# A new timetable for the strips of windowed attention: projections, Y, casts of keys and loads of x are moved, and the loop takes six strips a round

**Profiler page.** The page is one execution under the profiler, slowest core; times in us unless marked ns, Lnnn a source line. Parts: engine busy times, 40 slices in busy tenths (PEclk is TensorE's granted clock), DMA queues, the critical chain, the costliest instruction groups (busy, mean ns, idle before and its releaser), DMA issues.

```text
span 9184.0 us, 208496 instructions
## 1 busy us (share of the span) xinstructions
PE 8035.3 (87%) x76932; PEld 4839.5 (53%) x76932; DVE 5221.1 (57%) x9929; ACT 4672.3 (51%) x8702; POOL 2150.5 (23%) x1712
## 2 busy tenths in 40 slices
PE   6776899999999999999858989989989888998998
PEld 3333444444444444444445566666666666666665
DVE  5565677777777777777633444444444444444444
ACT  2221555555555555555525555555555555555554
POOL 0000333333333333333301211212111121121111
PEclk8888899999999999999969999999999999999999
DMA  4333343333433334333251111111111111111110
GB/s 119 113 114 104 88 98 87 91 94 84 100 83 94 94 84 98 86 92 94 71 45 34 44 40 34 44 40 35 43 40 43 35 43 41 34 44 40 35 43 24
DMA packets 480819, 612.84 MB, mean 67 GB/s; under 512 B 173263, under 2 KB 415697, under 8 KB 455317
## 3 DMA queue, kind: packets, MB, share of 16 engines
q1 hardware_dynamic: 480260, 605.46, 26.8%
HBM read 395.81 MB, written 166.64 MB: 61 GB/s over the span
## 4 chain that ended last, share of the span: by engine, by line
PE 28%; DVE 9%; ACT 7%; issue 5%; SPq 1%; DVEq 0%; ACTq 0%; DMA 0%; POOLq 0%; POOL 0%
PE P L1285 6%; PE P L1151 5%; PE P L1298 5%; PE P L1206 4%; ACT H L1358 4%; DVE H L1522 3%; PE P L1159 3%; DVE H L1515 2%; PE P L1314 2%; DVE Z L1537 2%; PE P L1125 1%; ACT Z L1383 1%; ACT L1383 1%; ACT L1346 1%; SPq L991 1%
## 5 line engine op out<-in xcount | busy, mean ns | idle before, releaser
L812 DVE TENSOR_REDUCE NM<-P 128x2 f32<-128x512 f32 x2888 | 1858.6, 686 | 719.2 <-PE P L645 714.3
L759 ACT ACTIVATE PROB<-P 128x512 f32<-128x512 f32 x2888 | 1491.1, 603 | 1090.7 <-PE P L660 1090.7
L1206 PE MATMUL P<-FC,XN 97*126 97x192 f32 x5408 | 1101.1, 343 | 15.7 <-ACT Y L1368 14.8
L1206 PEld LDWEIGHTS P<-FC,XN 97*126 97x126 f32 x5408 | 944.3, 197 | 167.9 <-issue 77.9
L660 PE MATMUL P<-QF,KS 32*128 32x256 f32 x11552 | 869.5, 417 | 94.0 <-DVE QF L806 93.2
L660 PEld LDWEIGHTS P<-QF,KS 32*128 32x128 f32 x11552 | 544.5, 192 | 642.0 <-DVE QF L806 506.6
L496 POOL TENSOR_TENSOR Y<-XHS,RNS 96x512 f32<-96x512 f32 x304 | 600.7, 2007 | 931.9 <-DMA RNS<-rnorm 931.9
L1352 ACT ACTIVATE SQ<-Z 96x512 f32<-96x512 f32 x260 | 163.8, 630 | 1286.5 <-DVE Z L1502 1286.5
L668 PE MATMUL P<-PROB,V 128*32 128x256 f32 x11552 | 797.8, 395 | 2.4 <-ACT PROB L759 1.5
L1368 ACT ACTIVATE Y<-P 126x384 f32<-126x384 f32 x1352 | 705.9, 570 | 109.2 <-PE P L1206 103.6
L1092 POOL TENSOR_TENSOR T<-T,Y 96x512 f16 (+1 forms) x260 | 299.2, 1151 | 1722.7 <-DVE Y L1526 1722.7
(11 more groups left out here) (141 smaller groups left out, 12209.9 us busy)
## 6 DMA issues: line engine op xcount, KB each, us to landing
RBC<-sums SPq DMA_DIRECT2D x456, 160.0 KB, 3.1
X<-x2map SPq DMA_DIRECT2D x52, 1344.0 KB, 8.4
XHS<-xhat SPq DMA_DIRECT2D x76, 768.0 KB, 6.4
RNS<-rnorm SPq DMA_DIRECT2D x38, 1536.0 KB, 9.2
x2map<-XHS SPq DMA_DIRECT2D x76, 768.0 KB
T<-in_x SPq DMA_DIRECT2D x52, 960.0 KB
out<-T SPq DMA_DIRECT2D x52, 960.0 KB, 4.9
X<-in_x SPq DMA_DIRECT2D x32, 1536.0 KB, 13.3
```

The costliest lines, as they stand in the source:

```text
L759: A.activation(PROB[:, par, u, :], P[:, B_ST[u], :], ACT.Exp, scale=DQ ** -0.5).then_inc(act_exp, 1)
L812: V_.tensor_reduce(NM[:, :, 32 * u + DQ], P[:, B_S[u], :].rearrange("p (a m) -> p a m", a=2), axis=AX.X, op=ALU.max).then_inc(dve_max, 1)
L1206: m = M.matmul(P[0:KW, 5 + (r + 2) % 3, i * MLP:(i + 1) * MLP], xnf[:, RI * WX * w:RI * WX * w + KW], FC1[:, :], start=True, stop=True)
```

**Starting point.**

| | before |
|---|---|
| median of 3 runs | 9166.02 us |
| the profiled execution | 9185.78 us, span 9184.0 us |
| PE busy | 8035.3 us (87%) |
| DVE busy | 5221.1 us (57%) |
| ACT busy | 4672.3 us (51%) |
| POOL busy | 2150.5 us (23%) |
| `L660` transposed scores | 11552 matmuls, 869.5 us busy, 417 ns each |
| `L812` row maxima on VectorE | 2888 times, 1858.6 us busy, 686 ns each |

**Task.**

```python
y = _layernorm(tok, norm1_w, norm1_b)            # tok: the 256 pixels of each patch, 96 channels
q = (y @ wq).reshape(b * n, ps * ps, HEADS, hd_q).transpose(0, 2, 1, 3)   # HEADS = 4, hd_q = 16
k = (y @ wk).reshape(b * n, ps * ps, HEADS, hd_q).transpose(0, 2, 1, 3)
v = (y @ wv).reshape(b * n, ps * ps, HEADS, hd_v).transpose(0, 2, 1, 3)   # hd_v = 24
scores = jnp.einsum('bhnd,bhmd->bhnm', q, k) / jnp.sqrt(jnp.float32(hd_q))
attn = jax.nn.softmax(scores, axis=-1)
out = jnp.einsum('bhnm,bhmd->bhnd', attn, v)
out = out.transpose(0, 2, 1, 3).reshape(b * n, ps * ps, c)
tok = out @ wproj + tok
...                                              # patches are added back, overlaps are averaged
```

**Change tried.**

- `OUT_STEP`: the projections of chunks 4 to 7 of the strip before come two patches later (at patches 3, 5, 7, 9 and not 1, 3, 5, 7).
- `GROUP_STEP`: VectorE inverts the sums of the last group one patch later (patch 2 and not 1).
- The cast of key chunk 1 of the next strip comes at patch 18 and no longer at patch 0 of that strip.
- GpSimd makes Y's chunks 0 to 3 of the next strip ahead of group 1 and not behind it, and chunks 4 to 7 ahead of group 2 and not behind it.
- Each half of x in a strip has a semaphore of its own, so Y's chunks 0 to 3 wait for the left half alone; SyncE fetches the left half ahead of key chunk 6 and of the store of the strip before, and the right half behind the spreading of group 1's sums. Key chunk 7 is moved while those sums are gathered.
- The loop takes six strips a round, so 6 rounds and not 18.

```diff
@@ -243,9 +243,10 @@
 
 
 QK_STEP = {2: 0, 3: 2, 4: 4, 5: 6, 6: 8, 7: 10, 0: 15, 1: 17}
-OUT_STEP = {4: 1, 5: 3, 6: 5, 7: 7, 0: 12, 1: 14, 2: 16, 3: 18}
+OUT_STEP = {4: 3, 5: 5, 6: 7, 7: 9, 0: 12, 1: 14, 2: 16, 3: 18}
 GROUPS = ((0, 5), (5, 10), (10, 15), (15, NPOS))
-GROUP_STEP = (6, 11, 16, 1)
+GROUP_STEP = (6, 11, 16, 2)
+ROUND = 6
 NCK = 8
 CKC = W // NCK
 CK = CKC * PATCH
@@ -290,8 +291,8 @@
         P = ctx.enter_context(nc.psum_tensor("P1", [128, 8, 512], fp32))
         B_ST, B_S, B_MT, B_OV, B_CK = (0, 1, 2, 3), (4, 5, 4, 5), 0, 6, 7
 
-        (w_loaded, x_loaded, rn_loaded, sh_loaded, stored) = (sem(n) for n in (
-            "w_loaded", "x_loaded", "rn_loaded", "sh_loaded", "stored"))
+        (w_loaded, rn_loaded, sh_loaded, stored) = (sem(n) for n in ("w_loaded", "rn_loaded", "sh_loaded", "stored"))
+        x_loaded = [sem(f"x_loaded_side{i}") for i in range(2)]
         z_stored, dve_fold = sem("z_stored"), sem("dve_fold")
         (sums_in, recip_out, rb_loaded, sp_passed) = (sem(n) for n in ("sums_in", "recip_out", "rb_loaded", "sp_passed"))
         ks_loaded = [sem(f"ks_loaded{i}") for i in range(4)]
@@ -315,7 +316,7 @@
         heads = lambda t, o: t[:, o:o + 128].rearrange("c (h d) -> c h d", h=HEADS)
         in_image = dict(skip_runtime_bounds_check_because="windows and strips lie in the image by their shapes")
 
-        def counter(eng, k):
+        def counter(eng, k, strips_each=ROUND):
 
             if k is None:
                 return lambda s, per, off: s * per + off
@@ -323,17 +324,17 @@
 
             def count(s, per, off):
                 if per not in base:
-                    base[per] = eng.snap(k * (2 * per))
+                    base[per] = eng.snap(k * (strips_each * per))
                 return base[per] + (s * per + off)
             return count
 
         def strips(eng, body):
 
             body(0, counter(eng, None), None, False, True)
-            with eng.Fori(0, nstrip // 2 - 1) as k:
+            with eng.Fori(0, (nstrip - 2) // ROUND) as k:
                 n = counter(eng, k)
-                body(1, n, k, True, True)
-                body(2, n, k, True, True)
+                for s in range(1, ROUND + 1):
+                    body(s, n, k, True, True)
             body(nstrip - 1, counter(eng, None), None, True, False)
 
         block = ctx.enter_context(nc.Block())
@@ -363,7 +364,7 @@
             for side in range(2):
                 half = slice(side * (W // 2), (side + 1) * (W // 2))
                 for p in BOTH:
-                    sp.dma_start(XH[p, 0, :, half], x0[p, :, half]).then_inc(x_loaded, 16)
+                    sp.dma_start(XH[p, 0, :, half], x0[p, :, half]).then_inc(x_loaded[side], 16)
             sp.dma_start(flat(RN[:, :, :]), rnorm[0:1, 0:TOK].to_broadcast([C, TOK])).then_inc(rn_loaded, 16)
             zrow = ACCO[0:C + 1, 0:B * 2 * W // PATCH, :].rearrange("c x r -> c (x r)").rearrange("c (b n) -> c b n", b=B)
             for p in BOTH:
@@ -375,7 +376,7 @@
 
                 if k is None:
                     return s // NPOS, s % NPOS, min(s % NPOS * STEP, H - PATCH)
-                u = sp.snap(k * 2 + s)
+                u = sp.snap(k * ROUND + s)
                 b = sp.snap(u // NPOS)
                 i = nc.s_assert_within(sp.snap(u - b * NPOS), 0, LAST, **in_image)
                 return b, i, nc.s_assert_within(sp.snap(i * STEP - (i // LAST) * PULL), 0, H - PATCH, **in_image)
@@ -427,7 +428,7 @@
                     tok = bass.ds(nc.s_assert_within(sp.snap(r * W), 0, (H - PATCH) * W, **in_image), TOK)
                     src = xhat[:, bass.ds(b, 1), tok].rearrange("c a (r w) -> (c a) r w", w=W)
                 for p in BOTH:
-                    sp.dma_start(XH[p, (s + 1) % 2, :, half], src[p, :, half]).then_inc(x_loaded, 16)
+                    sp.dma_start(XH[p, (s + 1) % 2, :, half], src[p, :, half]).then_inc(x_loaded[side], 16)
 
             def next_place(s, k):
                 return place(s + 1, k)
@@ -450,18 +451,16 @@
                 keys(s, n, 4)
                 spread(s, n, 0, not prev, gathered=lambda: keys(s, n, 5))
                 hold(sp, sp_passed, stored, n(s, 64, PADS - 32 if prev else PADS))
+                if follow:
+                    fetch(s, k, 0)
+                keys(s, n, 6)
                 if prev:
                     hold(sp, sp_passed, dve_out, n(s, NCK, 0))
                     store(s - 1, k, 1)
-                if follow:
-                    fetch(s, k, 0)
-                keys(s, n, 6)
+                spread(s, n, 1, not prev, gathered=lambda: keys(s, n, 7))
                 hold(sp, sp_passed, stored, n(s, 64, PADS))
                 if follow:
                     fetch(s, k, 1)
-                keys(s, n, 7)
-                spread(s, n, 1, not prev)
-                if follow:
                     keys(s + 1, n, 0)
                 if follow:
                     spread(s, n, 2, False, summed=lambda: keys(s + 1, n, 1))
@@ -488,8 +487,9 @@
             def fresh_y(s, n, c, first):
 
                 x = slice(c * CKC, (c + 1) * CKC)
+                if c % 4 == 0:
+                    hold(pool, pool_passed, x_loaded[c // 4], n(s, 32, 32))
                 if c == 0:
-                    hold(pool, pool_passed, x_loaded, n(s, 64, 64))
                     hold(pool, pool_passed, rn_loaded, n(s, 16, 16))
                 if not first:
                     hold(pool, pool_passed, pe_v, n(s - 1, NPOS, last_win(c) + 1))
@@ -566,14 +566,14 @@
                 if prev:
                     step += group(s - 1, n, 3, kind_before, step, s > 1)
                 step += group(s, n, 0, kind, step, prev)
-                step += group(s, n, 1, kind, step, prev)
                 if follow:
                     for c in range(4):
                         fresh_y(s + 1, n, c, False)
-                step += group(s, n, 2, kind, step, prev)
+                step += group(s, n, 1, kind, step, prev)
                 if follow:
                     for c in range(4, NCK):
                         fresh_y(s + 1, n, c, False)
+                step += group(s, n, 2, kind, step, prev)
                 return step
 
             KINDS = [0 if i == 0 else 2 if i == LAST else 1 for i in range(NPOS)]
@@ -592,7 +592,7 @@
                     while e + 1 < nstrip and KINDS[e % NPOS] == 1 and KINDS[(e + 1) % NPOS] == 1 and e // NPOS == s // NPOS:
                         e += 2
                     with pool.Fori(0, (e - s) // 2) as k:
-                        n = counter(pool, k)
+                        n = counter(pool, k, 2)
                         each = STEPS_MID
                         at = pool.snap(k * (2 * each) + step)
                         for a in range(2):
@@ -844,15 +844,14 @@
                         if at == j and (q < 3 or prev):
                             shares(s - (q > 2), n, q, not prev)
                     for c, at in QK_STEP.items():
-                        if c == 1 and j == 0:
-                            keys16(s, n, 1)
-                        elif c != 1 and at == j - 2 and (c > 1 or follow):
+                        if at == j - (2 if c != 1 else 1) and (c > 1 or follow):
                             keys16(s + (c < 2), n, c)
 
             n0 = counter(dve, None)
             queries16(0, n0, 0)
             queries16(0, n0, 1)
             keys16(0, n0, 0)
+            keys16(0, n0, 1)
             row_max(0, n0, 0)
             strips(dve, body)
             last = nstrip - 1
```

**Forecast.** TensorE was taken to bound the attention stage. Gains of 133 + 29 + 71 = 233 us, less a quarter, left some 180 us, so 8985 us was predicted, range 8900 to 9090 us.

**Outcome.** The kernel now needs 2.6% less time.

The kernel after takes 8928.37 us (median of 4 runs, 8926.12 to 8935.33), the kernel before 9159.64 us in the same comparison (median of 4 runs, 9151.93 to 9173.01). The ratio is 0.9741, 95% interval 0.9726 to 0.9755: it is faster by 231 us. The profiled execution of the kernel after took 8930.41 us and has a span of 8928.4 us. That of the kernel before took 9185.78 us, 26 us more than its median, so differences of the two profiles come out somewhat larger than 231 us.

What follows compares the result with a forecast made beforehand.

Steps and rivals of the forecast that it cites:

- The waits for Y, for the cast of keys and for ACCO are removed: TensorE in attention: waits of 51.3, 34.9 and 25.7 us in 3000 us go, 133 us over 38 strips.
- Twelve loop turns fewer: At the turns of the attention loop: twelve fewer at 2.4 us each give 29 us.
- Half of the clock dips go: TensorE's clock in attention: half of the dips go with the waits, 71 us over some 3570 us.
- A quarter is taken off the sum: From 233 us, a quarter off for VectorE's chain to query rows and sums through memory; some 180 us left.
- The strongest way to slower: Attention: late right half of x delays Y, group 2, projections: 114 us less 29 us, 9251 us; slower 4%.

**Why the prediction was right, and which of its sizes were off.**

The kernel became faster by 231 us, from 9159.64 to 8928.37 us; 8985 us was foretold, with 8900 to 9090 us as the range. **The main cause: TensorE bounds the attention stage; it stood still for GpSimd's Y (the scaled input of the next strip), for the cast of keys on VectorE, for the output that GpSimd folds (ACCO) and at loop turns, and at many of these places its clock then ran at 1.2 and not 2.4 GHz for about a patch, which is called a dip here. In the profiles the stage became 246.5 us shorter: 137 us of waits went, and 39 of 45 dips, for which some 109 us are left.** TensorE's busy time for the same 33860 matmuls of the stage fell by 102.4 us with the dips. That a dip costs time was also shown by adding work: with GpSimd making Y behind its folding again, as in the kernel before, 74 us of useless matmuls put into TensorE's wait for Y took the kernel from 0.9914 to 0.9868 of the time of the kernel before, some 42 us less (57.4 us less in the stage), with 26 dips fewer.

- *The waits for Y, for the cast of keys and for ACCO are removed, worth 133 us.* Right in kind, too high in size: over the stage they fell by 58.9, 22.0 and 30.4 us, 111 us. The wait for Y went away but for the one ahead of the first strip, and that for ACCO but for two behind the last one; the wait for the cast only halved.
- *Twelve loop turns fewer, worth 29 us.* The wait fell by 26 us, as TensorE now stands still for 2.8 us at a turn (14.1 us in 5) and not 2.4. With the dips behind them the turns are worth more than their waits: with two strips a round put back alone, the ratio to the kernel before rose from 0.974 to 0.980, some 57 us.
- *Half of the clock dips go, worth 71 us.* This term was mis-sized: 39 of 45 went, and they are worth 102 us by TensorE's busy time or 109 us as what the waits leave over. The mechanism was right, and the share of one half had no row behind it.
- *A quarter is taken off the sum, since TensorE meets its next limit.* This step failed. TensorE's wait for the query rows from VectorE was 93.2 us before and is 90.3 us after, and the sums that GpSimd waits for did not reach TensorE, whose wait for ACCO fell to 12.2 us. That the sum without the discount, 233 us, is so near to the 231 us measured is luck: the waits came out 22 us and the turns 3 us too high, the clock 31 to 38 us too low.
- *The strongest way to slower: a late right half of x holds Y, then group 2, then the projections.* It did not come. From 1000 to 4000 us GpSimd waited 2.2 us in all for x. Its last Y chunk of a strip does wait for TensorE, 266.4 us in all, but GpSimd then still waits for the sums of group 2, the third group of patches in a strip:

```profile
2099.39 1.94 POOL L496 TENSOR_TENSOR Y<-XHS,RNS 96x512 f32<-96x512 f32 x1 [7.11 <-PE P L636]
2106.80 0.52 POOL L543 TENSOR_TENSOR EDGE<-OS,RBC 128x160 f32<-128x160 f32 x1 [5.46 <-DMA RBC<-sums]
```

In this timeline of GpSimd after the change, 5.46 us are free between the Y chunk and the group, so Y ahead of group 2 costs nothing in this strip.

The real danger lay elsewhere and was not seen: with SyncE's order of transfers put back alone, the kernel took 9299.28 us, 1.46% more than the kernel before beside it, against 0.974 of it with the new order. By the timelines of one strip in that run, the store of the strip before waited for the residual that had been moved to patch 9, key chunk 6 stood behind that store, and VectorE stood still for 7.23 us at its cast. TensorE's wait for the query rows rose from 79.0 to 316.2 us between 1000 and 4000 us.

By parts, each taken back alone: GpSimd's order (Y ahead of the folding) is worth some 158 us, the places of the projections 71 us, the six strips a round 57 us, the cast 19 us. They sum to 305 us and not 231, without SyncE's order, which alone costs 371 us when taken back; so the parts hang together: with one part back among the others' new places, its wait is larger than it was in the kernel before (79.0 against 51.3 us for Y and 51.5 against 25.7 us for ACCO, from 1000 to 4000 us). What each would bring alone on the kernel before was not run.

**What to carry to other kernels.**

When an engine whose clock falls behind gaps bounds a stage, price a gap at its own length plus the slow stretch behind it, read from the same matmuls a little later; here a gap of some 2.5 us often cost 2 to 3 us more. A wait that can't be removed may be worth filling with work that nobody needs. When one engine's step is moved later in a fixed timetable, look at what every in-order queue has put behind that step: here one store held a transfer that had nothing to do with it, and cost 4% of the kernel.

**What the runs showed of the hardware.**

- Not each gap lowers the clock. In the kernel before, a wait for Y of 2.74 us at 2070 us was followed by transposed scores of 1.15 us, full speed, and one of 2.34 us at 2261 us by 2.09 us. Of the 17 loop turns (2.0 to 2.7 us each) 16 were followed by a dip. Of the 36 waits for Y behind the first strip 15 were of 0.4 to 1.3 us, and none of these was followed by a dip; of the other 21, of 1.4 to 3.2 us, 17 were.
- A turn of the hardware loop costs TensorE 2.4 us with two strips in the body and 2.8 us with six, in the kernels before and after; with two strips a round and all else as after, it was 2.6 us. The profile's DMA queue for instructions carried 343 packets (5.62 MB) in both kernels with two strips a round and 316 (5.18 MB) in each one with six. The Trainium skill, in "Runtime: NRT & Kernel Launch", section "Instruction fetch mechanics", says that a taken branch to instructions outside the window of two pages that is held forces a DMA fetch of the target page before execution can go on. Fewer packets with fewer turns agree with this, though they name no engine; no run here shows that the wait is this fetch, and the profile lists it as issue, with no releaser.
- A transfer of keys within SBUF landed 2.0 us after its issue in the median of the kernel before, and 7.7 us at the longest.
